# Layout of the weighted expert outputs in the two mixture-of-experts layers of an audio tower

## The chip, the cores and the metric

The kernel runs on the 8 cores of one Trainium2 chip, eight of the 64 input samples on each core, with no traffic between cores. The metric is device microseconds of the slowest core, for one execution. A core has TensorE (matrix products, into PSUM), VectorE (DVE), ScalarE (ACT), GpSimd (POOL, which works on SBUF) and SyncE (SP, which issues the transfers here).

## What is computed

A convolutional tokenizer turns each sample into 128 tokens of 64 channels. Two layers of attention and mixture of experts follow. Everything is float32. What matters here is the end of both expert layers (8 experts, two of them with a weight above zero for each token):

```
# layer 0, flat = rmsnorm(x), weights [tokens, 8]
out = zeros
for e in range(8):
    hh = silu(flat @ w1[e].T) * (flat @ w3[e].T)
    out = out + weights[:, e:e+1] * (hh @ w2[e].T)
h = h + x + out
# layer 1, combine [tokens, 8]
out = tokens
for e in range(8):
    out = out + combine[:, e:e+1] * (gelu(tokens @ w1[e] + b1[e]) @ w2[e] + b2[e])
h = h + out
```

So each token and channel has eight weighted terms and one residual term, and the kernel adds these nine.

## The kernel before

A core's 8 samples are two streams (u = 0 and 1) of four samples (q = 0 to 3). Tokens lie on the 128 partitions, samples and channels along the free dimension. Each engine has one instruction queue, woven from the two streams by a fixed string per engine (`ORDER`), so an instruction that waits holds all that stand behind it on its engine. Semaphores order the engines among themselves.

Both expert layers end alike. For each sample q TensorE writes the eight experts' outputs, 8 x 64 columns, in one PSUM bank (line 866 of the first layer, line 954 of the second). `weigh` (L1264, on DVE) multiplies the bank by the token's eight weights and writes the product in the SBUF buffer `combined`, seen as `tmp`. A sample's part of it has 9 x 64 elements: eight experts and, as the ninth, a residual that GpSimd writes earlier (L580 for the first layer, L603 for the second). Before the change a part is stored as nine rows of 64 channels.

Then the nine terms are added, in one of two ways. In the first layer, and for samples 2 and 3 of the second, DVE does it in one reduction (`total`, L1271), which reads nine elements 64 elements apart for each of the 64 outputs. For samples 0 and 1 of the second layer (`POOLED = 2`) GpSimd does it by a tree: 256, 128 and 64 additions in place (L527) and 64 more with the residual (L530).

The first layer's sums go on to the next normalization and attention. The second layer's are the output: SyncE stores samples 0 and 1 of a stream when GpSimd has both (semaphore `pooled`) and then samples 2 and 3 when DVE has both (`fin_ready`). Its order of stores is stream 1 first (two stores), then stream 0 (two stores), all at L442.

DVE's queue at the end has, after the last normalization: three multiplications and a reduction of stream 1, the routing of stream 0 (L1201 to L1258), with stream 1's last multiplication inside it, and then stream 0's four multiplications among the last three reductions. `WT` is the tile of weights, `hidden` in the names of these rows is `fin`, the output, and `H` is `H4`, the first layer's sum.

Of the kernel before, what the change touches and what calls it, by code (L numbers as in the profile page):

```python
# [20 lines left out]
ALU = mybir.AluOpType  # L21
ACT = mybir.ActivationFunctionType
AX = mybir.AxisListType.X
# [5 lines left out]
HB = B // U  # L29
PR = HB // 2  # L30
NT, C = 128, 64
# [10 lines left out]
NE = 8  # L42
# [57 lines left out]
def width(pack):  # L100
    return sum(n for _, n in PACKS[pack])
# [41 lines left out]
def wide(col, n):  # L143

    return col.unsqueeze(2).broadcast_to([128, col.shape[1], n])


def build(nc, xtaps, srcs, out):
    ctx = ExitStack()
    with ctx:  # L150
        def sb(name, shape, dt=F32):
            return ctx.enter_context(nc.sbuf_tensor(name, shape, dt))
# [4 lines left out]
        def sbs(name, shape, dt=F32):  # L157
            return [sb(f"{name}_{u}", shape, dt) for u in range(U)]

        def sems(name):  # L160
            return [sem(f"{name}_{u}") for u in range(U)]

        V, A, P, T = nc.vector, nc.scalar, nc.gpsimd, nc.tensor
# [15 lines left out]
        for name in PACKS:  # L179
            t = sb(f"pack_{name}", [128, width(name)])  # L180
# [44 lines left out]
        combined = sbs("combined", [128, HB * (NE + 1) * C])  # L225
# [6 lines left out]
        def tokens(bufs, first):  # L232
            return at(bufs, first, 1, "p (b c) -> p b c", b=HB)
# [31 lines left out]
        H2 = sbs("H2", [128, HB, C])  # L265
# [20 lines left out]
        x2 = sbs("x2", [128, HB, C])  # L286
# [7 lines left out]
        f = [tokens(gates, 5), tokens(hidden, 19)]  # L294
# [11 lines left out]
        sa = [at(gates, 2 * n, 2, "p t -> p t") for n in range(3)]  # L306
        hh = at(hidden, 0, 2 * NJ, "p (j t) -> p j t", j=NJ)

        tmp = [t[:, :].rearrange("p (b e c) -> p b e c", b=HB, e=NE + 1) for t in combined]
        H4 = sbs("H4", [128, HB, C])  # L310

        vs0, vs, hr = tokens(gates, 0), tokens(gates, 3), tokens(hidden, 10)
# [3 lines left out]
        fin = tokens(hidden, 15)  # L316
# [82 lines left out]
        pooled = sems("pooled")  # L399
# [15 lines left out]
        def rectified(part):  # L415

            cols = slice(part * (L1 // 4), (part + 1) * (L1 // 4))
            return [t.rearrange("p (h c) -> p h c", h=2)[:, :, cols] for t in (h1[:, 1:L1 + 1], h1raw[:, :])]
# [29 lines left out]
        def _(pool):  # L448
# [67 lines left out]
            def stream(u):  # L516
                c = Chain(pool, pool_chain[u])

                def total(q):

                    yield
                    pool.wait_ge(weighted[u], HB + q + 1)
                    pool.wait_ge(residual_ready[u], 1 + PR)
                    n = NE
                    while n > 1:
                        n //= 2
                        c.mark(P.tensor_tensor(tmp[u][:, q, 0:n, :], tmp[u][:, q, 0:n, :], tmp[u][:, q, n:2 * n, :], ALU.add))  # L527
                        yield
                        c.wait()
                    P.tensor_tensor(fin[u][:, q, :], tmp[u][:, q, 0, :], tmp[u][:, q, NE, :], ALU.add).then_inc(pooled[u], 1)  # L530

                def inverse_root(n, k, r):
                    pool.wait_ge(var_ready[u], k)
                    P.tensor_tensor(rstd[n][u][:, r], var[n][u][:, r], neg_half[:, r], ALU.pow).then_inc(rstd_ready[u], 1)  # L534


                yield
                pool.wait_ge(hdev_ready[u], 1)
                pool.wait_ge(landed["att"], 16)
                P.tensor_tensor(hdkv[u][:, :, :, :],  # L540
                                hdev[u][:, :, :].rearrange("p (b h) d -> p b (h d)", b=HB).unsqueeze(1)
                                .broadcast_to([128, 2, HB, C]),
                                W["kvw"].rearrange("p (k c) -> p k c", k=2).unsqueeze(2).broadcast_to([128, 2, HB, C]),
                                ALU.mult).then_inc(hdkv_ready[u], 1)
                yield
                pool.wait_ge(hdev_ready[u], 2)
                P.tensor_tensor(zdev[u][:, :, :].rearrange("p b (h d) -> p (b h) d", d=HC), hdev[u][:, :, :],
                                wide(hmd[u][:, :], HC), ALU.add).then_inc(zdev_ready[u], 1)
                yield
                pool.wait_ge(z_ready[u], 1)  # L550
                pool.wait_ge(h1_written[u], 1)
                P.tensor_tensor(hz[u][:, :, :], H1[u][:, :, :], z1[u][:, :, :], ALU.add).then_inc(hz_ready[u], 1)

                yield
                inverse_root(0, 1, slice(0, HB))
                yield
                pool.wait_ge(var_ready[u], 1)
                c.mark(P.tensor_tensor(zrstd[u][:, :], zvar[u][:, :], neg_half[:, :], ALU.pow))
                yield

                pool.wait_ge(z_ready[u], 2)
                c.wait()
                P.tensor_tensor(Z[u][:, :, :], dev[0][u][:, :, :], wide(zrstd[u][:, :], C), ALU.mult)\
                    .then_inc(zdev_ready[u], 1)

                yield
                pool.wait_ge(rope_ready[u], 1)
                P.tensor_tensor(qT[u][:, :, :], rope[0][u][:, 1, :, :], rope[1][u][:, 1, :, :], ALU.add)\
                    .then_inc(qT_ready[u], 1)

                yield
                pool.wait_ge(x2_ready[u], 1)
                P.tensor_tensor(x2w[u][:, :, :], x2[u][:, :, :], W["ln2"].unsqueeze(1).broadcast_to([128, HB, C]), ALU.mult)\
                    .then_inc(rms_ready[u], 1)
                yield
                pool.wait_ge(ms_ready[u], 1)
                P.tensor_tensor(rms[u][:, :], ms[u][:, :], neg_half[:, :], ALU.pow).then_inc(rms_ready[u], 1)

                yield
                P.tensor_tensor(tmp[u][:, :, NE, :], H2[u][:, :, :], x2[u][:, :, :], ALU.add)\  # L580
                    .then_inc(residual_ready[u], 1)

                for p in range(PR):
                    r = slice(2 * p, 2 * p + 2)
                    yield
                    pool.wait_ge(var_ready[u], 2 + p)
                    c.mark(P.tensor_tensor(rstd[1][u][:, r], var[1][u][:, r], neg_half[:, r], ALU.pow))  # L587
                    yield
                    c.wait()
                    P.tensor_tensor(rvar[u][:, r], rstd[1][u][:, r], rstd[1][u][:, r], ALU.mult).then_inc(rstd_ready[u], 1)  # L590
                    yield
                    pool.wait_ge(rstd_ready[u], 2 + p)
                    pool.wait_ge(proj_act[u], 5 + 2 * p)
                    P.tensor_tensor(vs[u][:, r, :], vs0[u][:, r, :], wide(rvar[u][:, r], C), ALU.mult)                        .then_inc(vs_ready[u], 1)
                for p in range(PR):
                    yield
                    inverse_root(2, 4 + p, slice(2 * p, 2 * p + 2))

                for p in range(PR):
                    r = slice(2 * p, 2 * p + 2)  # L600
                    yield
                    pool.wait_ge(split_ready[u], 2 + p)
                    P.tensor_tensor(tmp[u][:, r, NE, :], f[1][u][:, r, :], hr[u][:, r, :], ALU.add)\  # L603
                        .then_inc(residual_ready[u], 1)

                for q in range(POOLED):
                    yield from total(q)

            weave(ORDER["gpsimd"], stream(0), stream(1), weights())

        @block.tensor
# [505 lines left out]
        def _(dve):  # L1117
# [19 lines left out]
            for n in range(NCH):  # L1137
# [3 lines left out]
                                axis=AX, op=ALU.max).then_inc(conv1_pooled, 1)  # L1141
            dve.wait_ge(conv1_pooled, NCH)
            dve.wait_ge(col_ready, 1)
            dst, src = rectified(1)
# [116 lines left out]
            def weigh(u, q, k, o):  # L1261

                dve.wait_ge(down_mm[u], (k - 1) * HB + q + 1)
                V.tensor_tensor(tmp[u][:, q, 0:NE, :], o.rearrange("p (e c) -> p e c", e=NE),  # L1264
                                WT[k - 1][u][:, q, :].unsqueeze(2).broadcast_to([128, NE, C]), ALU.mult)\
                    .then_inc(weighted[u], 1)

            def total(u, q, k, dst):

                dve.wait_ge(weighted[u], (k - 1) * HB + q + 1)  # L1270
                return V.tensor_reduce(out=dst[:, q, :], in_=tmp[u][:, q, :, :].rearrange("p e c -> p c e"), axis=AX,  # L1271
                                       op=ALU.add)

            def stream(u):
                c = Chain(dve, dve_chain[u])
# [406 lines left out]
```

## Time and profile before

| | |
|---|---|
| time, median of 2 runs | 158.37 us (157.75 to 159.0) |
| the profiled execution's own time | 158.08 us |
| span of its slowest core, core 5 | 156.3 us (the others 155.2 to 156.0) |
| PE busy | 141.6 us, 91% |
| DVE busy | 115.6 us, 74%, 308 instructions |
| ACT busy | 63.4 us, 41% |
| POOL busy | 54.9 us, 35%, 100 instructions |
| multiplications L1264 | 16, 10.8 us |
| reductions L1271 | 12, 9.2 + 4.5 us |

The span runs from a core's first to its last instruction; the time is 1.8 us longer than the slowest span. Shares over the whole span mix stages with different limits: the first layer's experts, from about 83 to 127 us, keep TensorE busy nearly always, and the last 10 us hold mostly DVE's and GpSimd's work.

### The profile page before, as it was taken

Reading aid. Unit: us, or ns where it says so; the run is one execution under the profiler, and the core shown is the slowest. Engines: PE = TensorE matmul, PEld = TensorE weight load, DVE = VectorE, ACT = ScalarE, POOL = GpSimd, SP = SyncE. Lnnn points to the kernel's source line nnn. Section 1 sums busy time; section 2 is a strip of 40 time slices with the busy share of each in tenths; the row PEclk is TensorE's granted clock in tenths of the full one; section 3 lists DMA queues with packets and bytes.
Section 4 is the critical chain, followed back from the end, with each engine's and each line's share of the span. In section 5 each row is a group of like instructions: output and inputs, shape, how many; then the busy total and the mean of one; then the engine's idle time right before and its main releaser. Section 6 shows DMA issues by size and latency. Waiting matters only on the chain.

```text
span 156.3 us, 2503 instructions; the slowest of 8 cores (155.2 to 156.3 us)
## 1 busy us (share of the span) xinstructions
PE 141.6 (91%) x881; PEld 104.7 (67%) x881; DVE 115.6 (74%) x308; ACT 63.4 (41%) x141; POOL 54.9 (35%) x100
## 2 busy tenths in 40 slices
PE   6798999995969989999999999999999996999970
PEld 2243464652556735887777877899999992889960
DVE  0285373799969767854548598789999998788994
ACT  3110175663001737555274573970602203466410
POOL 4272437042566690000761000000433325346182
PEclk9999999999999999999999999999999999999996
DMA  5999940000000000000000000000000000000002
GB/s 119 200 355 345 312 176 0 0 0 2 0 4 0 2 0 2 4 0 0 0 0 0 0 4 2 0 0 4 0 0 0 0 4 0 0 2 4 0 0 67
DMA packets 2364, 6.29 MB, mean 40 GB/s; under 512 B 1264, under 2 KB 1392, under 8 KB 2096
## 3 DMA queue, kind: packets, MB, share of 16 engines
q1 hardware_dynamic: 2208, 5.98, 12.9%
q10 hardware_dynamic: 144, 0.16, 0.4%
q8 instruction: 7, 0.11, 0.3%
q14 instruction: 5, 0.04, 0.1%
HBM read 5.87 MB, written 0.26 MB: 39 GB/s over the span
## 4 chain that ended last, share of the span: by engine, by line
PE 62%; DVE 22%; ACT 6%; issue 5%; DMA 3%; DVEq 0%
PE PS L842 13%; PE PS L866 8%; PE PS L863 5%; PE PS L656 5%; PE PS L806 4%; PE PS L669 3%; DMA pack_conv<-conv 3%; PE PS L785 3%; DVE hidden L1271 3%; DVE h1raw L1140 3%; PE PS L759 2%; PE PS L795 2%; DVE combined L1264 2%; ACT hidden L1009 2%; PE PS L954 2%
## 5 line engine op out<-in xcount | busy, mean ns | idle before, releaser
L656 PE MATMUL PS<-zeros 128*128 128x512 bf16 x91 | 24.2, 379 | 0.0
L842 PE MATMUL PS<-FT,w13h 128*128 128x512 f32 x44 | 18.2, 413 | 0.1
L1080 ACT ACTIVATE gates<-PS 128x512 f32<-128x512 f32 x22 | 12.5, 599 | 12.4 <-PE PS L842 12.4
L842 PE MATMUL PS<-FT,w13l 128*128 128x512 f32 x44 | 17.3, 392 | 0.0
L866 PEld LDWEIGHTS PS<-pack_moe,hidden 128*128 128x128 f32 x128 | 17.0, 191 | 0.0
L866 PE MATMUL PS<-pack_moe,hidden 128*128 128x64 f32 x128 | 16.9, 265 | 0.0
L1464 DVE TENSOR_TENSOR hidden<-PS,gates 128x512 f32<-128x512 f32 x22 | 14.6, 685 | 1.5 <-ACT gates L1080 1.1
L587 POOL TENSOR_TENSOR rstd<-var,neg_half 128x2 f32<-128x2 f32 x4 | 3.2, 794 | 32.6 <-DVE var L1184 32.6
L656 PEld LDWEIGHTS PS<-zeros 128*128 128x128 bf16 x91 | 8.9, 102 | 6.1 <-issue 0.7
L863 PE MATMUL PS<-pack_moe,hidden 128*128 128x192 f32 (+1 forms) x48 | 11.7, 326 | 0.0
L1264 DVE TENSOR_TENSOR combined<-PS,WT 128x512 f32<-128x512 f32 x16 | 10.8, 685 | 0.9 <-PE PS L954 0.6
L842 PEld LDWEIGHTS PS<-FT,w13h 128*128 128x128 f32 x44 | 8.3, 188 | 3.4 <-ACT FT L983 0.6
L1424 DVE TENSOR_REDUCE nmx<-PS 128x4 f32<-128x512 f32 x8 | 5.5, 689 | 5.6 <-PE PS L785 5.6
L1271 DVE TENSOR_REDUCE H<-combined 128x64 f32<-128x576 f32 x8 | 9.2, 1150 | 0.2
L842 PEld LDWEIGHTS PS<-FT,w13l 128*128 128x128 f32 x44 | 8.3, 188 | 1.2
L534 POOL TENSOR_TENSOR rstd<-var,neg_half 128x2 f32<-128x2 f32 (+1 forms) x6 | 5.2, 873 | 10.3 <-DVE var L1184 6.6
L954 PEld LDWEIGHTS PS<-pack_moe,hidden 128*128 128x128 f32 x64 | 8.5, 192 | 0.2
L954 PE MATMUL PS<-pack_moe,hidden 128*128 128x128 f32 x64 | 8.4, 275 | 0.0
L806 PEld LDWEIGHTS PS<-va,hidden 128*128 128x128 f32 x64 | 7.9, 192 | 0.5 <-issue 0.5
L1056 ACT ACTIVATE hidden<-hidden 128x512 f32<-128x512 f32 x8 | 5.0, 630 | 7.8 <-DVE hidden L1428 7.7
L785 PE MATMUL PS<-hidden,ublk 128*128 128x512 f32 x16 | 8.2, 591 | 0.0
L527 POOL TENSOR_TENSOR combined<-combined 128x256 f32<-128x256 f32 (+2 forms) x12 | 5.9, 500 | 6.4 <-DVE combined L1264 6.3
(229 smaller groups left out, 316.2 us busy)
## 6 DMA issues: line engine op xcount, KB each, us to landing
pack_moe<-moe SPq DMA_DIRECT2D x1, 1952.0 KB, 17.6
pack_att<-att SPq DMA_DIRECT2D x1, 1034.5 KB, 13.0
xw<-xtaps SPq DMA_DIRECT2D x4, 192.0 KB, 6.1
pack_const<-const SPq DMA_DIRECT2D x1, 546.0 KB, 8.9
pack_moe<-moe SPq DMA_DIRECT2D x1, 512.0 KB, 18.5
pack_tok<-tok SPq DMA_DIRECT2D x1, 386.0 KB, 7.7
pack_conv<-conv SPq DMA_DIRECT2D x1, 384.0 KB, 7.1
out<-hidden SPq DMA_DIRECT2D x4, 64.0 KB, 1.7
```

The lines of the kernel that those rows point to most:

```text
L527: c.mark(P.tensor_tensor(tmp[u][:, q, 0:n, :], tmp[u][:, q, 0:n, :], tmp[u][:, q, n:2 * n, :], ALU.add))
L656: T.matmul(bank(u, n), zeros[:, 0:128], zeros[:, :], start=True, stop=True)
L785: T.matmul(o, ublk[u][:, t // 2, t % 2, :], kblk[u][:, t // 2, :, :], start=False, stop=True)\
L806: ins = T.matmul(bank(u, 0)[:, at:at + VW], pT[s % 2][u][:, h, :], va[u][:, s, h // (NH // NKV), :], start=True, stop=True)
L842: ins = T.matmul(bank(u, k % 3), w[:, j, n, :].bitcast(F32R), FT[u][:, :, :].bitcast(F32R), start=(m == 0), stop=(m == 1))
L863: T.matmul(o[:, es[0] * C:(es[-1] + 1) * C], hh[u][:, NE + t, q * NT:(q + 1) * NT], w2r[:, t, 0:len(es) * C], start=True, stop=False)
L866: ins = T.matmul(o[:, e * C:(e + 1) * C], hh[u][:, e, q * NT:(q + 1) * NT], w2[:, e, :], start=False, stop=(e == es[-1]))
L954: ins = T.matmul(o[:, j * 128:(j + 1) * 128], gg[u][:, j, q * NT:(q + 1) * NT], gw2[:, j, :], start=False, stop=(j == NK - 1))
L1080: A.activation(sa[j % 3][u][:, :], bank(u, 2 * j % 3), ACT.Silu).then_inc(act_ready[u], 1)
L1264: V.tensor_tensor(tmp[u][:, q, 0:NE, :], o.rearrange("p (e c) -> p e c", e=NE), WT[k - 1][u][:, q, :].unsqueeze(2).broadcast_to([128, NE, ...
L1271: return V.tensor_reduce(out=dst[:, q, :], in_=tmp[u][:, q, :, :].rearrange("p e c -> p c e"), axis=AX, op=ALU.add)
L1464: V.tensor_tensor(hh[u][:, j, :], bank(u, (2 * j + 1) % 3), sa[j % 3][u][:, :], ALU.mult)\
```

## The change

The ninths of a sample's part in `combined` change places: a part is now stored as 64 channels of nine elements, with the eight experts and the residual of a token and channel side by side. The part of each sample is where it was and has the size that it had. Four kinds of instruction have new access patterns; none is added, removed or moved:

- DVE's multiplication (16 times) walks its input as before, expert by expert and 64 channels in each, and writes each result 9 elements (36 bytes) behind the last.
- DVE's reduction (12 times) reads its 576 elements in the order of memory.
- GpSimd's tree (four times) adds runs of 4, of 2 and of 1 element, 9 elements apart from run to run, 64 runs each; its last addition reads single elements 9 apart and writes 64 in a row.
- GpSimd's residual (twice for the first layer, four times for the second) writes single elements 9 apart.

```diff
-        tmp = [t[:, :].rearrange("p (b e c) -> p b e c", b=HB, e=NE + 1) for t in combined]
+        tmp = [t[:, :].rearrange("p (b c e) -> p b c e", b=HB, c=C) for t in combined]
...
-                        c.mark(P.tensor_tensor(tmp[u][:, q, 0:n, :], tmp[u][:, q, 0:n, :], tmp[u][:, q, n:2 * n, :], ALU.add))
+                        c.mark(P.tensor_tensor(tmp[u][:, q, :, 0:n], tmp[u][:, q, :, 0:n], tmp[u][:, q, :, n:2 * n], ALU.add))
...
-                    P.tensor_tensor(fin[u][:, q, :], tmp[u][:, q, 0, :], tmp[u][:, q, NE, :], ALU.add).then_inc(pooled[u], 1)
+                    P.tensor_tensor(fin[u][:, q, :], tmp[u][:, q, :, 0], tmp[u][:, q, :, NE], ALU.add).then_inc(pooled[u], 1)
...
-                P.tensor_tensor(tmp[u][:, :, NE, :], H2[u][:, :, :], x2[u][:, :, :], ALU.add)\
+                P.tensor_tensor(tmp[u][:, :, :, NE], H2[u][:, :, :], x2[u][:, :, :], ALU.add)\
                     .then_inc(residual_ready[u], 1)
...
-                    P.tensor_tensor(tmp[u][:, r, NE, :], f[1][u][:, r, :], hr[u][:, r, :], ALU.add)\
+                    P.tensor_tensor(tmp[u][:, r, :, NE], f[1][u][:, r, :], hr[u][:, r, :], ALU.add)\
                         .then_inc(residual_ready[u], 1)
...
-                V.tensor_tensor(tmp[u][:, q, 0:NE, :], o.rearrange("p (e c) -> p e c", e=NE),
+                V.tensor_tensor(tmp[u][:, q, :, 0:NE].rearrange("p c e -> p e c"), o.rearrange("p (e c) -> p e c", e=NE),
                                 WT[k - 1][u][:, q, :].unsqueeze(2).broadcast_to([128, NE, C]), ALU.mult)\
                     .then_inc(weighted[u], 1)
...
-                return V.tensor_reduce(out=dst[:, q, :], in_=tmp[u][:, q, :, :].rearrange("p e c -> p c e"), axis=AX,
-                                       op=ALU.add)
+                return V.tensor_reduce(out=dst[:, q, :], in_=tmp[u][:, q, :, :], axis=AX, op=ALU.add)
```

GpSimd's queue at the end of the program, a piece of the difference (`combined` is the buffer of the terms, `hidden` in L530 the output; a form with three sizes is a strided write):

```order
-L527 TENSOR_TENSOR combined<-combined 128x256 x2
-L527 TENSOR_TENSOR combined<-combined 128x128 x2
+L527 TENSOR_TENSOR combined<-combined 128x64x4 x2
+L527 TENSOR_TENSOR combined<-combined 128x64x2 x2
 L527 TENSOR_TENSOR combined<-combined 128x64 x2
 L530 TENSOR_TENSOR hidden<-combined 128x64
-L527 TENSOR_TENSOR combined<-combined 128x256
+L527 TENSOR_TENSOR combined<-combined 128x64x4
 L530 TENSOR_TENSOR hidden<-combined 128x64
-L527 TENSOR_TENSOR combined<-combined 128x128
+L527 TENSOR_TENSOR combined<-combined 128x64x2
 L527 TENSOR_TENSOR combined<-combined 128x64
 L530 TENSOR_TENSOR hidden<-combined 128x64
```

These are the trees of stream 0's two samples and the rest of stream 1's second; they keep their places, and only their shapes differ.

DVE's last rows in the changed kernel, behind the routing of stream 0:

```order
L1258 SCALAR_TENSOR_TENSOR WT_0<-ex,lead 128x32 [waits dve_chain_0,ex_ready_0]
L1264 TENSOR_TENSOR combined<-PS,WT_0 128x8x64 [waits down_mm_0,weights_ready_0]
L1271 TENSOR_REDUCE hidden<-combined 128x64 [waits weighted_1,residual_ready_1]
L1264 TENSOR_TENSOR combined<-PS,WT_0 128x8x64 [waits down_mm_0] x2
L1271 TENSOR_REDUCE hidden<-combined 128x64 [waits weighted_0,residual_ready_0]
L1264 TENSOR_TENSOR combined<-PS,WT_0 128x8x64 [waits down_mm_0]
L1271 TENSOR_REDUCE hidden<-combined 128x64 [waits weighted_0,residual_ready_0]
```

Before, the same seven stand there in the same order, with 128x512 as the multiplication's form.

## Rows read from the trace of the kernel before

**Rows 1.** The page: its first line, span and slowest core.
```profile
span 156.3 us, 2503 instructions; the slowest of 8 cores (155.2 to 156.3 us)
```

**Rows 2.** Busy time by stretch, core 5; in brackets the number of instructions.
```profile
core 5: us, PE busy (x) PEld busy (x) DVE busy (x) ACT busy (x) POOL busy (x), PEclk, DMA share, GB/s
102.00:120.00 18.00, 18.00 (x145) 17.62 (x145) 17.00 (x42) 5.97 (x11) 4.58 (x7) 1.00 0.00 1
120.00:132.00 12.00, 10.64 (x78) 9.30 (x78) 11.49 (x41) 2.20 (x8) 3.46 (x9) 1.00 0.00 1
...
141.00:157.00 16.00, 10.47 (x86) 9.70 (x84) 12.07 (x23) 4.58 (x13) 7.71 (x18) 0.90 0.07 17
```

**Rows 3.** Chain that ended last, in order of time: start us, us, what.
```profile
127.05 0.41 PE PS L866 x4
...
127.48 0.70 DVE combined L1264
...
143.06 0.70 DVE combined L1264
...
153.10 1.12 DVE hidden L1271
```

**Rows 4.** Groups by form, DVE: line, names, shapes, count | busy us, mean ns | idle before.
```profile
L1264 DVE TENSOR_TENSOR combined<-PS,WT 128x512 f32<-128x512 f32 x16 | 10.8, 685 | 0.9 <-PE PS L954 0.6
L1271 DVE TENSOR_REDUCE H<-combined 128x64 f32<-128x576 f32 x8 | 9.2, 1150 | 0.2
...
L1424 DVE TENSOR_REDUCE nmx<-PS 128x4 f32<-128x512 f32 x8 | 5.5, 689 | 5.6 <-PE PS L785 5.6
...
L1271 DVE TENSOR_REDUCE hidden<-combined 128x64 f32<-128x576 f32 x4 | 4.5, 1136 | 0.3
...
L1214 DVE TENSOR_REDUCE rank<-beats 128x32 f32<-128x256 f32 x4 | 1.7, 414 | 0.1
```

**Rows 5.** Groups by form, GpSimd: the additions of the tree.
```profile
L527 POOL TENSOR_TENSOR combined<-combined 128x256 f32<-128x256 f32 x4 | 2.9, 726 | 6.3 <-DVE combined L1264 6.3
...
L527 POOL TENSOR_TENSOR combined<-combined 128x128 f32<-128x128 f32 x4 | 1.8, 454 | 0.1
...
L530 POOL TENSOR_TENSOR hidden<-combined 128x64 f32<-128x64 f32 x4 | 1.3, 317 | 0.2
...
L527 POOL TENSOR_TENSOR combined<-combined 128x64 f32<-128x64 f32 x4 | 1.2, 319 | 0.1
```

**Rows 6.** Timeline from 140 us: start us, us, engine, line, count [idle before].
```profile
141.22 1.28 DVE L1264 TENSOR_TENSOR combined<-PS,WT 128x512 f32<-128x512 f32 x2
...
143.06 0.69 DVE L1264 TENSOR_TENSOR combined<-PS,WT 128x512 f32<-128x512 f32 x1 [0.56 <-PE PS L954]
...
147.37 0.69 DVE L1264 TENSOR_TENSOR combined<-PS,WT 128x512 f32<-128x512 f32 x1
...
148.19 0.69 DVE L1264 TENSOR_TENSOR combined<-PS,WT 128x512 f32<-128x512 f32 x1
...
148.96 2.24 POOL L527 TENSOR_TENSOR combined<-combined 128x256 f32<-128x256 f32 x5 [3.64 <-DVE combined L1264]
...
149.86 1.30 DVE L1264 TENSOR_TENSOR combined<-PS,WT 128x512 f32<-128x512 f32 x2
...
152.31 0.69 DVE L1264 TENSOR_TENSOR combined<-PS,WT 128x512 f32<-128x512 f32 x1
...
153.10 1.12 DVE L1271 TENSOR_REDUCE hidden<-combined 128x64 f32<-128x576 f32 x1
153.32 0.32 POOL L530 TENSOR_TENSOR hidden<-combined 128x64 f32<-128x64 f32 x1
```

**Rows 7.** The stores' line: ns to issue (min/median/max), first and last start; landing.
```profile
L442 SPq DMA_DIRECT2D out<-hidden x4: 372/388/468, 152.5 to 154.2; - x4
...
DMA to landing us min/median/max: 1.7/1.7/1.8
```

## The prediction

> **What bounds the kernel now.** I read the page first, for the span of the slowest core, 156.3 us [rows 1]; then the busy time by stretch, since the change touches only the ends of the two expert layers; then the chain that ended last, for the engine that sets the end in them; then the groups by form for durations, and the timeline of the last 16 us for the slack between engines.
>
> The reader is to see three stretches. From 102 to 120 us, where stream 1's four multiplications and reductions lie and stream 0's begin, TensorE is busy all 18 us and DVE 17.00 of them: TensorE is the bound, with DVE 1.0 us behind it [rows 2]. From 120 to 132 us DVE has 11.49 of 12 us [rows 2]; here the chain leaves TensorE at 127.46 for stream 0's last multiplication of the first layer at 127.48 [rows 3]. From 143.06 us to the end the chain is DVE's: it begins with a multiplication that has waited 0.56 us for TensorE [rows 3, 6] and ends with the reduction at 153.10, done at 154.22 [rows 3]. GpSimd runs beside it without a gap from 148.96, where it had idled 3.64 us for stream 0's first weighted sample, to 153.64 [rows 6]. So GpSimd ends 0.58 us ahead of DVE. Behind both stand the stores, 0.39 us of SyncE each to issue and 1.7 us to land [rows 7].
>
> **The reductions become cheaper.** A reduction of 576 elements takes 1150 ns in the first layer and 1136 in the second [rows 4]. Reductions that read in the order of memory took 689 ns for 512 elements and 414 ns for 256 [rows 4]: (689 - 414) / 256 = 1.074 ns for each element, so 576 elements come to 414 + 320 x 1.074 = 758 ns. The first of these reads PSUM and the second SBUF, and I take one line through both. The hop of 256 bytes thus costs (1150 - 758) / 576 = 0.68 ns for an element, and the change gives back 0.39 us for each of the first eight reductions and 0.38 us for each of the last four: 4.6 us of DVE in all.
>
> **The multiplications become dearer.** No row here writes single words with gaps. From below the surcharge is 0: nothing in a multiplication gets cheaper, which excludes a gain. The nearest row is the hopping read, at 0.68 ns for an element. From above I allow a write twice that, 1.36 ns. For 512 elements that is 0, 0.35 or 0.70 us on top of 685 ns [rows 4]. I take 0.35 us, since that row is the same engine, the same buffer and one hop for each element, and keep both ends. Sixteen times 0.35 is 5.6 us, more than the 4.6 us that the reductions give: a multiplication and its reduction together come out even, but there are four more multiplications than reductions, and all four stand in the last stretch.
>
> The Trainium skill speaks to this rule in "Vector Engine (DVE) Microarchitecture Reference", section on measured stream behaviour on trn2: a port keeps its full rate only while its elements come in runs of at least two adjacent words; one source that hops at every element ran at 1.73 ns a column against 1.054, a destination that hops far at 1.71, and a destination alone that steps by 24 words at 2.50. For the read the trace agrees (1.074 + 0.68 = 1.75 ns). For the write, 1.71 would make the surcharge 0.34 us, which is my sum; 2.50 would make it 0.74 us, which is the rival below, and its step of 24 words is the nearer one to the 9 of this kernel.
>
> **GpSimd's additions become dearer.** Here too no row shows a hop. Dense, an addition costs (726 - 454) / 128 = 2.1 ns for an element [rows 5]. From 148.96 on GpSimd does two additions of 256 elements, three of 128, three of 64 and three with the residual: 512 + 384 + 192 + 192 = 1280 elements, by the means of rows 5 4.7 us, just its stretch. From below the surcharge is 0. From above each of two reads and one write pays 0.68 ns, 2.04 x 1280 = 2.6 us. I take 0.95 us: the 192 elements of the 64-element additions pay all three (0.39), the 192 of the last additions their two reads (0.26), and the 896 that come in runs of four or two half of one such charge (0.30), since half of those runs begin at an odd word. That last share is a choice, not a reading.
>
> **The path.** First layer: TensorE covers the pairs up to 127.46, as each is even. Then the multiplication at 127.48 is on the chain with its reduction: +0.35 - 0.39 = -0.04 us. GpSimd's residuals there (two, long before their use) cost nothing as long as they stay under its idle time.
>
> Last stretch, DVE: the two multiplications at 141.22 grow by 0.70, of which the wait of 0.56 covers all but 0.14 us. Behind that wait six multiplications (143.06, 147.37, 148.19, two from 149.86, 152.31) and four reductions are on DVE's chain [rows 6]: 6 x 0.35 - 4 x 0.38 = +0.58. So DVE ends 0.14 + 0.58 - 0.04 = 0.68 us later. Without the 0.56 us of cover it would be 1.24.
>
> Last stretch, GpSimd: it may start when stream 0's first sample is weighted. Ahead of that lie the 0.14, three multiplications (143.06, 147.37, 148.19) and one reduction: 0.14 + 1.05 - 0.38 - 0.04 = 0.77 us later. It then ends at 153.64 + 0.77 + 0.95 = 155.36, behind DVE, which ends at 154.90. What is late next is SyncE: it issues the store of GpSimd's samples first and only then DVE's, and one issue takes 0.39 us [rows 7]. The last store, issued at DVE's end of 154.22 before, now goes at 155.36 + 0.39 = 155.75, 1.5 us later.
>
> **The sum.** 158.08 us of the profiled execution + 1.5 = 159.6. The median of the two runs shown is 0.3 us above that execution, so I forecast 159.9 us, 1% slower.
>
> **Rival 1: a single written word costs more than a single read one.** With 0.70 us for each multiplication, DVE's last stretch is 1.40 - 0.56 + 6 x 0.70 - 4 x 0.38 = +3.5 us. And a pair in the first layer is no longer even: seven pairs ahead of 127.48 add 7 x 0.31 = 2.2 us to a DVE that has 1.5 us of idle time in those two stretches [rows 2], so 0.7 us reach the chain, and the eighth pair adds 0.3. In all +4.5 us: 162.9. For it speaks that a write has to fit one word in a wider line; against it, that the only hop that rows show cost 0.68. The skill's figure for the step of 24 words stands on its side. It decides from a multiplication of about 1.3 us on.
>
> **Rival 2: GpSimd is the bound.** With multiplications as in my sum, but the full 2.6 us on GpSimd, its end and the store's issue come 0.77 + 2.6 + 0.39 - 0.58 = +3.2 us later: 161.6. The Trainium skill, "GPSIMD Engine Reference", section on performance pitfalls, gives about half as much again for reads whose step is over 8 bytes. That is a smaller charge on the additions of single elements than I took; no run here shows it yet.
>
> **Rival 3, not slower: the write is buffered.** If a multiplication stays at 685 ns, DVE gains 0.39 + 4 x 0.38 = 1.9 us. But GpSimd starts only 0.39 + 0.38 = 0.77 us earlier, so with no surcharge on it the last store goes at 153.64 - 0.77 + 0.39 = 153.26, 1.0 us earlier: 157.4. With my 0.95 us on GpSimd the gain is gone, 158.4. This decides below a surcharge of about 0.3 us on a multiplication, where DVE's path breaks even, and only with GpSimd's charge well under my 0.95 us. A gain of 2% is not to be had from it. That the layout makes no difference anywhere is excluded by the 1150 ns of the reduction.
>
> **How the numbers follow.** The forecast 0.43 (159 to 161 us), rival 1 0.32 (161.5 to 164.5), rival 2 0.13 (161 to 162.5), rival 3 0.12 (157.4 to 158.5). Two per cent of 158.37 is 3.2 us, about what a measurement of this kernel can tell from no change, so the bound is 161.5 on one side and 155.2 on the other. Over 161.5 fall nearly all of rival 1, most of rival 2 and a little of the forecast: 0.43. Below 155.2: 0.02, for what I have not seen. Within 2%: 0.55. The range of 158.2 to 163.8 leaves out about 1 in 10 on each side: most of rival 3 and the upper end of rival 1. The forecast's own range is 159.0 to 161.0.
>
> **What would show it.** Each step has its line in the profile after: the reductions of L1271 near 758 ns (over 900 would prove the read's price wrong); the multiplications of L1264 near 1030 ns (1380 or more is rival 1, 690 is rival 3); the 64-element additions of L527 at 319 + 130 ns and L530 at 317 + 90 ns, and the 256-element ones at 726 + 90 ns; the last GpSimd addition ending after DVE's last reduction, with the chain at the end passing through L530; the busy time of TensorE from 102 to 120 us as before. The forecast is wrong if DVE idles for a new wait in the first layer, or if both surcharges are real but the stores do not queue behind GpSimd.

## The result and the profile after

| | before | changed |
|---|---|---|
| time, median | 158.41 us (42 runs) | 159.4 us (43 runs) |
| ratio to before, 95% interval | | 1.0066 (1.0049 to 1.0083) |
| the profiled execution's own time | 158.08 us | 161.08 us |
| span of its slowest core | 156.3 us (155.2 to 156.3) | 159.3 us (155.8 to 159.3) |
| DVE busy | 115.6 us | 117.8 us |

The change costs 0.66%, 1.0 us, with its interval clear of 1. The spans alone mislead. The profiled execution of the changed kernel was a long one, and its slowest core, core 7, is 1.8 us later than core 5 before already at the first multiplication: 106.95 against 105.17. Its granted TensorE clock had fallen to 0.50, the lower of its two levels (1.2 GHz), from 28 to 30 us, after TensorE had been busy 0.85 of the 2 us from 24 to 26; from 32 us on it was 1.00 (2.4 GHz) again. Core 5 had 1.00 all the way from 20 to 40 us before. So stages are compared here by their lengths.

DVE's groups by form in the changed kernel, as in [rows 4]:

```profile
L1264 DVE TENSOR_TENSOR combined<-PS,WT 128x512 f32<-128x512 f32 x16 | 16.8, 1082 | 0.5 <-PE PS L866 0.4
L1271 DVE TENSOR_REDUCE H<-combined 128x64 f32<-128x576 f32 x8 | 6.0, 749 | 0.2
...
L1271 DVE TENSOR_REDUCE hidden<-combined 128x64 f32<-128x576 f32 x4 | 3.0, 744 | 0.3
```

A multiplication takes 397 ns more (1082 against 685) and a reduction 401 ns less in the first layer, 392 ns less in the second. A pair is even to 5 ns, and the four multiplications without a reduction are the surplus.

GpSimd's groups, as in [rows 5]:

```profile
L527 POOL TENSOR_TENSOR combined<-combined 128x256 f32<-128x256 f32 x4 | 2.9, 727 | 7.2 <-DVE combined L1264 7.2
L527 POOL TENSOR_TENSOR combined<-combined 128x128 f32<-128x128 f32 x4 | 1.8, 470 | 0.1
...
L530 POOL TENSOR_TENSOR hidden<-combined 128x64 f32<-128x64 f32 x4 | 1.5, 368 | 0.2
L527 POOL TENSOR_TENSOR combined<-combined 128x64 f32<-128x64 f32 x4 | 1.3, 335 | 0.1
```

Its additions hardly notice the layout: +1, +16, +51 and +16 ns. The timeline of the last stretch, as in [rows 6]:

```profile
143.12 3.00 DVE L1264 TENSOR_TENSOR combined<-PS,WT 128x512 f32<-128x512 f32 x3
...
147.34 0.63 DVE L1208 TENSOR_TENSOR lead<-below 128x256 f32<-128x256 f32 x1
...
149.55 1.08 DVE L1264 TENSOR_TENSOR combined<-PS,WT 128x512 f32<-128x512 f32 x1
...
150.69 1.07 DVE L1264 TENSOR_TENSOR combined<-PS,WT 128x512 f32<-128x512 f32 x1
...
151.84 2.27 POOL L527 TENSOR_TENSOR combined<-combined 128x256 f32<-128x256 f32 x5 [4.16 <-DVE combined L1264]
152.25 2.00 DVE L1264 TENSOR_TENSOR combined<-PS,WT 128x512 f32<-128x512 f32 x2
...
155.02 1.07 DVE L1264 TENSOR_TENSOR combined<-PS,WT 128x512 f32<-128x512 f32 x1
...
156.19 0.75 DVE L1271 TENSOR_REDUCE hidden<-combined 128x64 f32<-128x576 f32 x1
156.34 0.36 POOL L530 TENSOR_TENSOR hidden<-combined 128x64 f32<-128x64 f32 x1
```

The wait of 0.56 us for TensorE is gone: three multiplications stand in a row from 143.12. From that start to the end of the span it is 159.3 - 143.12 = 16.2 us, against 156.3 - 141.22 = 15.1 before [rows 1, 6]: 1.1 us more. Between the first layer's last multiplication, now at 129.37, and this one lie 13.75 us, before 13.74 [rows 3, 6]. What the first layer itself adds stands ahead of that, from the first of its eight multiplications to the last [rows 3]. The first one before:

```profile
105.17 0.69 DVE L1264 TENSOR_TENSOR combined<-PS,WT 128x512 f32<-128x512 f32 x1
```

And the first, the seventh and the eighth after:

```profile
106.95 1.08 DVE L1264 TENSOR_TENSOR combined<-PS,WT 128x512 f32<-128x512 f32 x1
...
126.20 1.08 DVE L1264 TENSOR_TENSOR combined<-PS,WT 128x512 f32<-128x512 f32 x1 [0.19 <-PE PS L866]
...
129.37 1.08 DVE L1264 TENSOR_TENSOR combined<-PS,WT 128x512 f32<-128x512 f32 x1 [0.21 <-PE PS L866]
```

That is 127.48 - 105.17 = 22.31 us before and 129.37 - 106.95 = 22.42 us after. So the first layer adds 0.11 us, with two waits for TensorE that were not there before.

In the last stretch DVE ends 156.94 - 143.12 = 13.82 us behind its first multiplication, before 154.22 - 141.22 = 13.00: 0.82 us more. Counted from the start of one instruction to the start of the next, the eight multiplications take 2.73 us more (0.34 us each, since the next instruction starts before one has ended), the four reductions 1.57 us less, the filled wait gives back 0.56, and the routing takes 0.22 more. This last term is one instruction that the change does not touch, L1208: 0.63 us instead of 0.42, in all eight cores. GpSimd's addition of 256 elements (146.96 to 147.69) now overlaps it, where it had ended 0.04 us ahead of it before. That the overlap is the cause is not shown.

GpSimd ends at 156.70, 0.24 us ahead of DVE's 156.94. The stores' line shows what that still costs:

```profile
L442 SPq DMA_DIRECT2D out<-hidden x4: 373/432/467, 155.5 to 157.2; - x4
```

The last store is issued at 157.2, not at 156.94, since GpSimd's store, issued from about 156.7, holds the queue. From DVE's end to the end of the span it is 2.36 us, before 156.3 - 154.22 = 2.08: 0.28 us more. In all the stages grow by 0.11 + 0.01 + 0.82 + 0.28 = 1.2 us in this trace, and the time by 1.0 us (0.8 to 1.3).

### The profile page after: what moved, and what is told of

It reads as the page before. It is cut to its first block, busy times and chain, and to the rows that moved or that the text cites. A ratio compares the mean times of both kernels' runs of the same rounds, so it can differ in the third digit from the quotient of the medians.

```text
span 159.3 us, 2503 instructions; the slowest of 8 cores (155.8 to 159.3 us)
## 1 busy us (share of the span) xinstructions
PE 141.8 (89%) x881; PEld 105.6 (66%) x881; DVE 117.8 (74%) x308; ACT 63.5 (40%) x141; POOL 54.6 (34%) x100
## 4 chain that ended last, share of the span: by engine, by line
PE 66%; DVE 20%; ACT 5%; issue 4%; DMA 3%; DVEq 0%
PE PS L842 13%; PE PS L866 8%; PE PS L656 5%; PE PS L863 5%; PE PS L806 4%; PE PS L669 3%; PE PS L785 3%; DMA pack_conv<-conv 3%; DVE h1raw L1140 3%; PE PS L954 3%; DVE combined L1264 3%; PE PS L759 2%; PE PS L795 2%; PE PS L646 1%; PE PS L889 1%
## 5 line engine op out<-in xcount | busy, mean ns | idle before, releaser
L1264 DVE TENSOR_TENSOR combined<-PS,WT 128x512 f32<-128x512 f32 x16 | 16.8, 1082 | 0.5 <-PE PS L866 0.4
L866 PEld LDWEIGHTS PS<-pack_moe,hidden 128*128 128x128 f32 x128 | 17.0, 191 | 0.0
L954 PEld LDWEIGHTS PS<-pack_moe,hidden 128*128 128x128 f32 x64 | 8.5, 192 | 0.2
L527 POOL TENSOR_TENSOR combined<-combined 128x256 f32<-128x256 f32 (+2 forms) x12 | 6.0, 511 | 7.4 <-DVE combined L1264 7.2
L863 PEld LDWEIGHTS PS<-pack_moe,hidden 128*128 128x128 f32 x48 | 7.7, 193 | 0.5 <-DVE hidden L1463 0.2
```

The costliest lines, as they stand in the source:

```text
L527: c.mark(P.tensor_tensor(tmp[u][:, q, :, 0:n], tmp[u][:, q, :, 0:n], tmp[u][:, q, :, n:2 * n], ALU.add))
L863: T.matmul(o[:, es[0] * C:(es[-1] + 1) * C], hh[u][:, NE + t, q * NT:(q + 1) * NT], w2r[:, t, 0:len(es) * C], start=True, stop=False)
L866: ins = T.matmul(o[:, e * C:(e + 1) * C], hh[u][:, e, q * NT:(q + 1) * NT], w2[:, e, :], start=False, stop=(e == es[-1]))
L954: ins = T.matmul(o[:, j * 128:(j + 1) * 128], gg[u][:, j, q * NT:(q + 1) * NT], gw2[:, j, :], start=False, stop=(j == NK - 1))
L1264: V.tensor_tensor(tmp[u][:, q, :, 0:NE].rearrange("p c e -> p e c"), o.rearrange("p (e c) -> p e c", e=NE), WT[k - 1][u][:, q, :].unsqueez ...
```

## The experiments

My theory after the result: eight dearer multiplications in the last stretch, less four cheaper reductions there and the wait that was filled, are the 1.0 us; the first layer is even and GpSimd carries 0.2 us at most. Rivals: the first layer, or GpSimd's additions, hold the loss. Each ratio below is to the kernel before as measured beside that run, so ratios can be compared and medians only roughly.

**The reductions alone.**

```diff
--- the kernel before
-                return V.tensor_reduce(out=dst[:, q, :], in_=tmp[u][:, q, :, :].rearrange("p e c -> p c e"), axis=AX,
+                return V.tensor_reduce(out=dst[:, q, :], in_=tmp[u][:, q, :, :].rearrange("p e c -> p (e c)").rearrange("p (c e) -> p c e", e=NE + 1), axis=AX,
                                        op=ALU.add)
```

> The kernel before, with one edit: DVE's twelve reductions walk the 576 elements of a sample's part in the order of memory, so they add the wrong nine terms; multiplications and GpSimd are as before. It shows what the cheaper reductions are worth alone. My theory (DVE sets the end; a read in order saves 0.40 us for each reduction; GpSimd's last store queues behind it): reductions near 750 ns, DVE's last reduction ends 0.4 + 4 x 0.39 = 1.9 us earlier, but GpSimd starts its last trees only 0.8 us earlier and becomes the last to end, so the time falls by about 1.0 us, ratio 0.994. Rival (GpSimd never matters at the end): 1.9 us less, ratio 0.988. Rival (the reductions are hidden): ratio 1.000.

157.58 us, ratio 0.9951 (0.9918 to 0.9984). Groups by form, and the end of the chain, of this run:

```profile
L1271 DVE TENSOR_REDUCE H<-combined 128x64 f32<-128x576 f32 x8 | 6.0, 749 | 0.2
```

```profile
152.39 0.68 POOL combined L527
153.07 0.28 POOL hidden L530
153.35 0.42 POOL combined L527
...
153.84 0.32 POOL combined L527
...
154.20 0.35 POOLq L150
```

The chain now ends in GpSimd's tree, as expected. DVE's last reduction starts at 153.64 and ends at 154.39, GpSimd's last addition at 154.56. Of the 1.9 us that the sum for DVE gave only 0.8 us (0.3 to 1.3) came off the time, so the rival without GpSimd (0.988) falls. But DVE itself did not gain 1.9 us either. Counted from the first multiplication it ends 1.34 us earlier, with two new waits for TensorE in the last stretch, 0.20 us in front of the routing and 0.33 us at stream 0's third product. GpSimd ends 0.58 us earlier.

**The multiplications alone.**

```diff
--- the changed kernel
-                return V.tensor_reduce(out=dst[:, q, :], in_=tmp[u][:, q, :, :], axis=AX, op=ALU.add)
+                return V.tensor_reduce(out=dst[:, q, :], in_=tmp[u][:, q, :, :].rearrange("p c e -> p (c e)").rearrange("p (e c) -> p c e", c=C), axis=AX, op=ALU.add)
```

> The changed kernel, with one edit: DVE's reductions hop by 64 elements again, so they add the wrong nine terms; multiplications write with gaps of nine. It shows what the dearer multiplications cost when nothing is given back. My theory: multiplications 1082 ns, reductions 1150 ns. First layer: seven pairs of +0.40 against 1.5 us of idle DVE, then one more pair on the chain: +1.7 us. Last stretch: 0.80 - 0.56 + 6 x 0.40 = +2.6. In all +4.3 us against the kernel before, ratio 1.027. Rival (the first layer hides it all behind TensorE): +2.6 us, ratio 1.017.

162.79 us, ratio 1.0261 (1.0206 to 1.0316), +4.1 us against +4.3 expected and +2.6 of the rival. Groups by form:

```profile
L1264 DVE TENSOR_TENSOR combined<-PS,WT 128x512 f32<-128x512 f32 x16 | 16.8, 1081 | 0.1
L1271 DVE TENSOR_REDUCE H<-combined 128x64 f32<-128x576 f32 x8 | 9.2, 1148 | 0.2
```

The two halves of the change are -0.8 and +4.1 us, while together they are +1.0: they do not add. Without cheaper reductions beside them the first layer's multiplications reach the chain too, since DVE had little idle time there: from the first layer's first multiplication to its last it is 23.62 us instead of 22.31, and 0.4 us more come until the last stretch begins.

**The old layout for GpSimd's samples.** All else as changed; nothing is left out.

```diff
--- the changed kernel
+        rows = [t[:, :].rearrange("p (b e c) -> p b e c", b=HB, e=NE + 1) for t in combined]
...
-                V.tensor_tensor(tmp[u][:, q, :, 0:NE].rearrange("p c e -> p e c"), o.rearrange(
+                V.tensor_tensor(rows[u][:, q, 0:NE, :] if k == 2 and q < POOLED else tmp[u][:, q, :, 0:NE].rearrange("p c e -> p e c"), o.rearrange(
...
```

> The changed kernel, with the old layout for the four samples that GpSimd adds (samples 0 and 1 of the second layer): their multiplications write rows of 64, their residuals and trees are as before. All else as changed; the result is the reference's. It removes the four multiplications that have no cheaper reduction beside them. My theory: in the last stretch four multiplications of +0.40 stand against four reductions of -0.39, of the eight dearer multiplications of the first layer each has its reduction; so the time is that of the kernel before within 0.2 us, ratio 1.000. Rival (the loss comes from the first layer, where multiplications end later and the reductions only later give it back): the loss stays, ratio 1.006.

158.44 us, ratio 1.0020 (0.9990 to 1.0050). Its multiplications have a mean of 980 ns, twelve of the dear kind and four of the cheap. The interval takes in no change and leaves out the changed kernel's 1.0066. So the four multiplications whose sum GpSimd makes carry most of the loss, with or without their trees; the next run parts these two. The trace keeps about 0.4 of the changed kernel's 1.2 us, more than the 0.2 that I expected: 0.11 in the first layer and 0.23 behind DVE's end, where GpSimd again ends only 0.26 us ahead of DVE and the stores queue.

**GpSimd's trees in the old rows.**

```diff
--- the changed kernel
-                        c.mark(P.tensor_tensor(tmp[u][:, q, :, 0:n], tmp[u][:, q, :, 0:n], tmp[u][:, q, :, n:2 * n], ALU.add))
+                        c.mark(P.tensor_tensor(rows[u][:, q, 0:n, :], rows[u][:, q, 0:n, :], rows[u][:, q, n:2 * n, :], ALU.add))
...
-                    P.tensor_tensor(fin[u][:, q, :], tmp[u][:, q, :, 0], tmp[u][:, q, :, NE], ALU.add)
+                    P.tensor_tensor(fin[u][:, q, :], rows[u][:, q, 0, :], rows[u][:, q, NE, :], ALU.add)
```

> The changed kernel, with GpSimd's trees (and the last addition with the residual) walking rows of 64 elements as before, so they add the wrong terms; DVE and the residual's writes are as in the changed kernel. It takes the tree's part of the change away. My theory (the four surplus multiplications on DVE cost it, the trees' own surcharge is 0.2 us in all): the time falls by at most 0.2 us against the changed kernel, ratio to the kernel before 1.005 to 1.007. Rival (GpSimd's slower additions set the end, as my prediction had it): 0.5 us or more of the loss goes away, ratio 1.003 or less.

159.19 us, ratio 1.0065 (1.0035 to 1.0095): in the time the loss stays whole. Its tree's additions took 726, 457, 320 and 319 ns, within 3 ns those of the kernel before. So it is the multiplications on DVE. What GpSimd's additions add is smaller than the time resolves, but the trace shows it: its stages are 0.3 us shorter than those of the changed kernel, 0.2 of it behind DVE's end, in all eight cores. The residuals' writes have no run of their own: put back together with the trees, they would leave words of `combined` that DVE reads and nothing has written, so there is no time for that kernel. Each of these writes takes 10 or 11 ns more than before (467 against 456 ns, 738 against 728).

**A table of steps.** Eleven multiplications write into a dead buffer, one walks channel by channel, four stay as changed, and the reductions read a table of inputs.

```diff
--- the changed kernel
+        scratch, source = xw[:, 512:HALF], packs["att"]
+        write_steps = {(1, 1): (2, 4, 8, 0), (1, 2): (None, None, 16, 24), (0, 1): (3, 5, 12, 17), (0, 2): (None, None, 32, 55)}
+        read_steps = {(1, 1): (1, 2, 4, 8), (1, 2): (None, None, 16, 32), (0, 1): (64, -2, -3, -3), (0, 2): (None, None, 2, 64)}
...
```

> The changed kernel, with DVE's instructions used as a table of prices: eleven of its sixteen multiplications write into a dead buffer with steps of 2, 3, 4, 5, 8, 12, 16, 17, 24, 32 and 55 words (the rest with 9, and one of these walks channel by channel, so that it writes runs of 8 and hops through PSUM by 64 words), and the twelve reductions read a table of inputs with steps of 1, 2, 3, 4, 8, 16, 32 and 64 words. So the outputs are not the reference's, and the time says nothing: only the durations of these instructions are read. Theory 1 (a single written word costs 0.75 to 0.8 ns at any gap): all multiplications near 1080 ns. Theory 2 (the gap matters): small gaps of 2 or 3 words cost less, about 690 to 900 ns, and 16, 24, 32 words cost most, 1400 ns and over. Reductions: step 64 1150 ns; at steps 2 and 3 about 750 ns if what counts is how many words of 16 bytes are used, 1150 if it is any gap.

Some of DVE's timeline, in this order: multiplications with a step of 2 words, of 4, the one that walks channel by channel, and those with 3, 24 and 32.

```profile
105.86 0.69 DVE L1276 TENSOR_TENSOR xw<-PS,WT 128x512 f32<-128x512 f32 x1
...
108.65 1.06 DVE L1276 TENSOR_TENSOR xw<-PS,WT 128x512 f32<-128x512 f32 x1
...
116.30 0.69 DVE L1276 TENSOR_TENSOR combined<-PS,WT 128x512 f32<-128x512 f32 x1
...
118.53 0.83 DVE L1276 TENSOR_TENSOR xw<-PS,WT 128x512 f32<-128x512 f32 x1
...
148.64 1.43 DVE L1276 TENSOR_TENSOR xw<-PS,WT 128x512 f32<-128x512 f32 x1
...
153.03 1.03 DVE L1276 TENSOR_TENSOR xw<-PS,WT 128x512 f32<-128x512 f32 x1
```

And reductions with steps of 2, 4, 64 and 3 words:

```profile
110.19 0.75 DVE L1287 TENSOR_REDUCE H<-pack_att 128x64 f32<-128x576 f32 x1
...
114.06 1.21 DVE L1287 TENSOR_REDUCE H<-pack_att 128x64 f32<-128x576 f32 x1
...
120.34 1.14 DVE L1287 TENSOR_REDUCE H<-pack_att 128x64 f32<-128x576 f32 x1
...
126.95 0.89 DVE L1287 TENSOR_REDUCE H<-pack_att 128x64 f32<-128x576 f32 x1
```

All of them, from the same timeline:

| step, words | multiplication writes, us | reduction reads, us |
|---|---|---|
| 1 | 0.69 (the kernel before) | 0.75 |
| 2 | 0.69 | 0.75, 0.75, 0.75 |
| 3 | 0.83 | 0.89, 0.93 |
| 4 | 1.06 | 1.21 |
| 5, 8, 9, 12 | 1.07, 1.09, 1.08, 1.07 | 8: 1.20 |
| 16, 17 | 1.08, 1.06 | 16: 1.16 |
| 24 | 1.43 | |
| 32, 55 | 1.03, 1.09 | 32: 1.15 |
| 64 | | 1.14, 1.12 |

Neither theory was quite right. Steps of up to 2 words are free, 3 costs a third, and from 4 words (16 bytes) on the price is flat, but for 24 words. Each step was written once, so 24 rests on one instruction. It took 1.43 us in each of the eight cores, and at its place in the changed kernel, with the step of 9, it took 1.08.

**Pairs of channels side by side.** Nothing is left out.

```diff
--- the changed kernel
-        tmp = [t[:, :].rearrange("p (b c e) -> p b c e", b=HB, c=C) for t in combined]
+        tmp = [t[:, :].rearrange("p (b k e w) -> p b k e w", b=HB, e=NE + 1, w=2) for t in combined]
...
-                V.tensor_tensor(tmp[u][:, q, :, 0:NE].rearrange("p c e -> p e c"), o.rearrange("p (e c) -> p e c", e=NE),
+                V.tensor_tensor(tmp[u][:, q, :, 0:NE, :].rearrange("p k e w -> p e k w"), o.rearrange("p (e k w) -> p e k w", e=NE, w=2),
...
```

> A third layout, nothing left out: two neighbouring channels stay together, so a part is stored as 32 pairs of channels x 9 terms x 2 channels. Multiplications write runs of two adjacent words 18 apart; reductions read nine words 2 apart (8 bytes) for each channel; GpSimd's trees add runs of 8, 4 and 2. Theory 1 (what costs is a single word by itself; runs of two go at full rate, and a step of 2 words stays near enough): multiplications 685 ns, reductions 750 ns, and the time is that of the run with cheaper reductions alone, 0.8 to 1.0 us under the kernel before, ratio 0.995. Rival (any gap costs): multiplications about 1080 ns and reductions 1150 ns, ratio 1.02 or more. Between: the reductions' step of 8 bytes costs 0.68 ns for each element and the multiplications nothing, ratio 1.000.

157.51 us, ratio 0.9973 (0.9937 to 1.0008), with both kinds cheap:

```profile
L1269 DVE TENSOR_TENSOR combined<-PS,WT 128x512 f32<-128x512 f32 x16 | 10.9, 687 | 2.2 <-PE PS L871 1.2 <-PE PS L959 0.9
L1276 DVE TENSOR_REDUCE H<-combined 128x64 f32<-128x576 f32 x8 | 6.0, 748 | 0.2
```

The durations bear theory 1 out. The time's interval just takes in no change, and also the 0.995 expected.

**The multiplication walks channel by channel**, in the changed layout; nothing is left out.

```diff
--- the changed kernel
-                V.tensor_tensor(tmp[u][:, q, :, 0:NE].rearrange("p c e -> p e c"), o.rearrange("p (e c) -> p e c", e=NE),
-                                WT[k - 1][u][:, q, :].unsqueeze(2).broadcast_to([128, NE, C]), ALU.mult)\
+                V.tensor_tensor(tmp[u][:, q, :, 0:NE], o.rearrange("p (e c) -> p c e", e=NE),
+                                WT[k - 1][u][:, q, :].unsqueeze(1).broadcast_to([128, C, NE]), ALU.mult)\
```

> The changed kernel with one edit and nothing left out: DVE's multiplication walks channel by channel, eight experts in each. So it writes runs of eight adjacent words and hops through PSUM by 64 words instead. One multiplication of the table of steps that walked like this took 690 ns. Theory (a hop costs DVE only on the SBUF side, as a lone word; in PSUM it is free): multiplications 690 ns, reductions 750 ns, GpSimd as in the changed kernel (0.2 us dearer than before) and last to end; so 1.0 - 0.2 = 0.7 to 0.8 us under the kernel before, ratio 0.995, and 1.1% under the changed kernel. Rival (the single multiplication of 690 ns was an exception, PSUM hops cost when TensorE writes other banks): multiplications 1000 ns or more, ratio 1.006.

157.62 us, ratio 0.9946 (0.9919 to 0.9974). Groups by form:

```profile
L1264 DVE TENSOR_TENSOR combined<-PS,WT 128x512 f32<-128x512 f32 x16 | 10.9, 686 | 2.2 <-PE PS L866 1.3 <-PE PS L954 0.9
L1271 DVE TENSOR_REDUCE H<-combined 128x64 f32<-128x576 f32 x8 | 6.0, 749 | 0.2
```

In this kernel the layout itself is better than the rows of 64. What lost the time was the walk that was kept with it: the same 512 products, written in the order of memory, take 686 ns instead of 1082, although PSUM is now read with a hop of 64 words. GpSimd's additions cost here about what they cost in the changed kernel (338 and 368 ns for 64 elements), and GpSimd ends 0.36 us after DVE.

**The order of stores**, with each of the last two layouts.

```diff
--- the kernels of the last two experiments
-                for q in range(0, HB, 2):
+                for q in (range(0, HB, 2) if u else (2, 0)):
```

> The layout by pairs of channels, with a second edit: SyncE stores stream 0's samples 2 and 3 (DVE's) first and samples 0 and 1 (GpSimd's) last. If the pairs run at full rate, DVE ends 1.9 us earlier than before and GpSimd 0.8 us earlier, so the last store is GpSimd's: issued behind DVE's it has to wait another 0.4 us only in the old order. My theory: 0.4 us less than the pairs alone, ratio to the kernel before 0.992. Rival (the queue of stores costs nothing): the same as the pairs alone, 0.995.

> The multiplication that walks channel by channel, and SyncE stores stream 0's samples 2 and 3 before samples 0 and 1. Theory: GpSimd's store no longer stands ahead of DVE's, 0.3 to 0.4 us less than the walk alone, ratio to the kernel before 0.992. Rival (the order of the stores is worth nothing): 0.995, the same as the walk alone.

With the pairs 157.29 us, 0.9939 (0.9901 to 0.9976); with the walk 157.33 us, 0.9934 (0.9906 to 0.9962). Both beat the kernel before, but neither is told apart from its kernel without the edit by its time: the intervals overlap. The traces do show a gain, 0.2 us behind DVE's end. My 0.4 us was too much: DVE waits 0.33 us for TensorE's third product of stream 0 in these kernels, so it ends only 0.2 us (pairs) and 0.36 us (walk) ahead of GpSimd, and one store always stands behind the other.

**The stages side by side.** Each figure is the median of the eight cores of the profiled execution; the cores lie within 0.04 us of it in the first three columns and 0.15 us in the fourth (but for two cores of the run with the multiplications alone, which take 1.0 us more up to the last stretch). The first row has lengths in us, the others what differs from it.

| kernel | first layer, first to last multiplication | up to the last stretch | last stretch, to DVE's end | from there to the end of the span | in all |
|---|---|---|---|---|---|
| before | 22.31 | 13.74 | 13.01 | 2.08 | 51.1 |
| changed | +0.11 | 0.00 | +0.83 | +0.28 | +1.2 |
| reductions alone | -0.11 | -0.37 | -0.86 | +0.66 | -0.7 |
| multiplications alone | +1.31 | +0.38 | +2.20 | -0.01 | +3.9 |
| GpSimd's samples in the old layout | +0.11 | 0.00 | +0.04 | +0.23 | +0.4 |
| GpSimd's trees in the old rows | +0.11 | -0.01 | +0.74 | +0.09 | +0.9 |
| pairs | -0.11 | -0.37 | -0.87 | +0.70 | -0.6 |
| pairs, order of stores | -0.10 | -0.37 | -0.87 | +0.51 | -0.8 |
| walk | -0.10 | -0.38 | -0.87 | +0.87 | -0.5 |
| walk, order of stores | -0.09 | -0.37 | -0.87 | +0.67 | -0.7 |

In the last four DVE ends 1.3 us earlier than before, and GpSimd and the stores take 0.5 to 0.9 us of it back. The pairs and the walk with the new order of stores are the best versions, about 0.6% under the kernel before; the times don't tell the two apart, and in the traces the pairs are 0.15 us ahead.

## Why the prediction was right, and where it was not

The forecast was 159.9 us, 1.5 us of loss, with a range of 159.0 to 161.0. Measured were 159.4 and 1.0, inside that range. The path in the last stretch was not the one forecast: DVE ended last and not GpSimd.

- **Reductions**: forecast 758 ns, measured 749 and 744. Right, by the line through two dense reductions.
- **Multiplications**: forecast +0.35 us by the price of the hopping read, measured +0.40. A write by itself costs 397 / 512 = 0.78 ns, a little over the 0.68 of a read. Rival 1, twice the price, fell: 1082 ns against its 1380.
- **The first layer**: forecast -0.04 us, measured +0.11, so nearly even. With reductions alone this stage changes by as little (-0.11). That TensorE covers only while the pairs are even is what the run with dear multiplications alone showed (+1.31). I had also written that the forecast is wrong if DVE idles for a new wait in the first layer. It does, 0.19 and 0.21 us, but the whole stage grew by only 0.11. The last four matrix instructions of this layer start 0.10 us later behind the first multiplication than before (21.82 against 21.72 us); why is open.
- **DVE's last stretch**: forecast 0.14 + 0.58 = 0.72 us, measured 0.82. With the measured mean durations the sum would be 0.79 - 0.56 + 6 x 0.397 - 4 x 0.392 = 1.04. It is less, as multiplications hold the queue for only 0.34 us more each, and it has in it 0.22 us of the routing, which my sum did not have.
- **GpSimd's additions**: this term was mis-sized. I put 0.95 us on them by DVE's price of a hop; by their means the same eleven additions cost 2 x 1 + 3 x 16 + 3 x 16 + 3 x 51 = 251 ns more. Counted from the first multiplication, GpSimd starts its last additions 1.10 us later (forecast 0.77) and ends 1.28 us later (forecast 1.72). So it did not end last, the chain does not pass through L530, and two signs that I named did not come. Rival 2 falls with it.
- **The stores behind GpSimd**: right as a mechanism, smaller than forecast. The last store went 0.26 us after DVE's end, not 0.85 after it. That it costs about as much of the span is in the traces: +0.28 where GpSimd ends 0.2 us ahead of DVE, +0.09 where the old trees let it end 0.4 us ahead. No run resolves it in the time.
- **Two errors against each other**: DVE's end was forecast 0.68 us later and came 0.95 later, 0.27 too little; behind DVE's end I had 0.85 us and 0.28 came, 0.57 too much. With GpSimd's additions at their measured 0.25 us my own path gives 153.64 + 0.77 + 0.25 + 0.39 = 155.05 for the last store, 0.83 us later, and so 159.2 us. The mis-sized term put the forecast at 159.9, on the other side of the measured 159.4, and it is partly luck that the range held it in spite of a wrong last engine.
- **Rival 3** asked for a write under 0.3 us dearer. It did not happen in the changed kernel, but the walk by channels made it happen. The rival's 157.4 for a GpSimd without surcharge, with the measured 0.25 us added, stands beside 157.62 measured. The closeness is partly luck: the rival gave DVE 1.9 us, and it gained 1.3.

On the pages: for a destination that steps by 24 words the Trainium skill's "Vector Engine (DVE) Microarchitecture Reference", section on measured stream behaviour on trn2, gives 2.50 ns a column against 1.054 for a contiguous one. That step took 1.43 us here, (1430 - 685) / 512 = 1.46 ns over the dense write, so the trace agrees. The price does not carry over to the step of 9 (1.08 us), nor to 32 or 55. The same section of the Trainium skill has the full rate only for runs of at least two adjacent words, and small non-adjacent steps dearer than large ones. Here single words at a step of 2 went at full rate (0.69 us), and steps of 4 to 17 cost what 55 did. The measurement decides.

The Trainium skill's "GPSIMD Engine Reference", section on performance pitfalls for Q7 kernels (the Q7 cores are GpSimd's processors), has half as much again for reads with a step over 8 bytes. By the 2.1 ns of a dense element, L530, where the two inputs hop, pays 51 ns / 64 = 0.8 ns more, 38%, which is not far from it. The 64-element additions of L527, where all three sides hop, pay 16 ns / 64 = 0.25 ns, 12%, which is.

## What to carry to other kernels

Price a change of layout on both sides: what the reader saves and what the writer pays are about the same for each lone word (0.68 and 0.78 ns here), so count the instructions of each kind on the stretch where the engine sets the end, and look for writers whose reader is another engine. Then turn the walk and not only the layout: the side that is written or read in SBUF should run in the order of memory, and the hop can go where it cost nothing, here PSUM. And look at which engine and which queue ends just behind the one that is being sped up: of the 1.9 us summed for DVE with the reductions alone, 1.3 us reached its end, as it waited anew for TensorE, and 0.8 us came off the time, as GpSimd and the stores came next.

## What the runs showed of the hardware that was not expected

- DVE reads PSUM with a hop of 64 words at full rate: 686 ns for 512 products over 16 instructions, as with dense reading (685).
- In SBUF a step of 2 words is free for a lone word in both directions (0.69 and 0.75 us), a step of 3 costs about 0.15 us an instruction, and from 4 words on the price is flat (1.03 to 1.09 us for writes, 1.12 to 1.21 for reads).
- A write with a step of 24 words took 1.43 us in all eight cores, beside 1.08 at 16, 1.06 at 17 and 1.03 at 32 words. Why is open.
- GpSimd's additions lose 1 to 16 ns with hops on all three sides (1 ns with runs of four, 16 with runs of two or one), and 51 ns when only the inputs hop. Why the second is dearer is open.
